# A two-stage graph network kernel: default rows spread out, two operands moved to PSUM, GpSimd's setup reordered

### What is the reference?

```python
edge_index = stack([src, dst])
h = maximum(layernorm(x), 0)
# two graph convolutions over the sorted edges
a = relu(segment_sum((h @ W1)[src], dst, N) + b1)
x = x + segment_sum((a @ W2)[src], dst, N) + b2
# aggregation over the incoming edges: mean, min, max, standard deviation
h = maximum(layernorm(x), 0)
m = concat([h[dst], h[src], edge_attr @ W_e + b_e]) @ W_pre + b_pre
deg  = clip(segment_sum(1, dst), 1)
mean = segment_sum(m, dst) / deg
var  = segment_sum(m * m, dst) / deg - mean * mean
std  = sqrt(relu(var) + 1e-5)
agg  = concat([mean, segment_min(m), segment_max(m), std])   # 0 without edges
out  = concat([h, agg, agg * log(deg + 1) / avg_log, agg * avg_log / log(deg + 1)])
x = x + (out @ W_post + b_post) @ W_lin + b_lin
```

### Which lines change?

- The one default row becomes 128 rows, eight rows apart, one for each partition that a node's slot is computed on; all 1024 rows behind the edges' rows are written with `relu(b1)` and `b2`, and `b1row` and `b1relu` now cover 128 partitions. `behind` holds `DEFAULT + 1 + 8 p` on partition p.
- `b2`, which VectorE adds to the node rows in `bias`, is copied into PSUM once and read from there.
- The squares of the means and the variance are kept in PSUM, in the bank of the transposed sums (`pM2`), and no longer in the SBUF buffer `m2`. TensorE's `back` waits for `var_ready` and stands last in its loop; ScalarE's `means_out` stands ahead of `inputs`, and VectorE's `spread_in`, `spread` and ScalarE's `spread_root` run one step earlier.
- GpSimd makes its tables of positions ahead of the identity, and the load of the first indices is split in two, so that the first gathers wait for the first group's indices alone.
- GpSimd waits at its end for all its transfers and then issues `dma_reset`.

```diff
-        hop1 = nc.dram_tensor("hop1", (EP + 1, D), F32).ap()
-        hop2 = nc.dram_tensor("hop2", (EP + 1, D), F32).ap()
+        hop1 = nc.dram_tensor("hop1", (EP + P * APART, D), F32).ap()
+        hop2 = nc.dram_tensor("hop2", (EP + P * APART, D), F32).ap()
...
+        pB = ps[:, 7, 0:D]
+        pM2 = pR.rearrange("p (k f) -> p k f", f=P)[:, :, 0:D]
...
-                sp.dma_start(first_idx[:, :, :], dst[0:2 * ROWS].rearrange("(g p k) -> p g k", p=P, k=TILES)).then_inc(
-                    s_first, 16)
+                firsts = dst[0:2 * ROWS].rearrange("(g p k) -> p g k", p=P, k=TILES)
+                sp.dma_start(first_idx[:, 0, :], firsts[:, 0, :]).then_inc(s_first, 16)
+                sp.dma_start(first_idx[:, 1:, :], firsts[:, 1:, :]).then_inc(s_firsts, 16)
...
             pool.memset(ident[:, :], 0.0).then_inc(s_ident0, 1)
+            pool.iota(iota_hi[:, :], pattern=[[1, COLS]], base=0, channel_multiplier=0,
+                      allow_small_or_imprecise_dtypes=True).then_inc(s_iota, 1)
+            pool.iota(behind[:, :], pattern=[[0, 1]], base=DEFAULT + 1, channel_multiplier=APART,
+                      allow_small_or_imprecise_dtypes=True)
+            pool.iota(bins[:, :], pattern=[[1, BINS]], base=1, channel_multiplier=0,
+                      allow_small_or_imprecise_dtypes=True).then_inc(s_iota, 1)
             pool.wait_ge(s_ident0, 1)
             pool.wait_ge(s_init, 2)
             pool.affine_select(out=ident[:, :], ...
-            pool.iota(iota_hi[:, :], ...
             pool.affine_select(out=upper[:, :], ...
-            pool.iota(bins[:, :], ...
...
+                    if n == 0 and t == TILES:
+                        pool.wait_ge(s_firsts, 16)
+                        settle(pool)
...
+            for k in range(3):
+                pool.wait_ge(results_scattered[k], 16 * all_ends(k) + 64 * sum(groups_in(b) for b in range(k, EB, 3)))
+            for n in range(Y_N):
+                pool.wait_ge(hop2_gathered[n], 16 * all_sources(n) + 64 * len(range(n, G, Y_N)))
+            pool.dma_reset()
...
             def back(j):
                 pe.wait_ge(sums_scanned, j + 1)
-                need(pe, moments_read, j)
+                need(pe, var_ready, j)
...
-                    act.dma_start(hop1[DEFAULT:DEFAULT + 1, :], b1relu[:, :]).then_inc(s_def, 16)
-                    act.dma_start(hop2[DEFAULT:DEFAULT + 1, :], b2all[0:1, :]).then_inc(s_def, 16)
+                    apart = lambda hop: hop[DEFAULT:DEFAULT + P * APART].rearrange("(p s) f -> p s f", s=APART)
+                    every = lambda t: t[:, :].rearrange("p (o f) -> p o f", o=1).to_broadcast([P, APART, D])
+                    act.dma_start(apart(hop1), every(b1relu)).then_inc(s_def, 16)
+                    act.dma_start(apart(hop2), every(b2all)).then_inc(s_def, 16)
...
-                need(act, var_ready, j - 1)
-                A(m2[j % 2][:, :, :], ms[j % 2][:, :, 0:D], ACT.Square).then_inc(moments_read, 1)
+                A(pM2, ms[j % 2][:, :, 0:D], ACT.Square).then_inc(moments_read, 1)
...
+                if 4 <= i < G + 4:
+                    means_out(i - 4)
                 if 2 <= i < G + 2:
                     inputs(i - 2)
...
-                if 5 <= i < G + 5:
-                    spread_root(i - 5)
+                if 4 <= i < G + 4:
+                    spread_root(i - 4)
...
-            link(V.scalar_tensor_tensor(base1[:, :], base0[:, :], -1.0 - DEFAULT, ps[:, 2, 0:NB], ALU.add, ALU.add))
+            dve.wait_ge(s_iota, 2)
+            link(V.scalar_tensor_tensor(base1[:, :], base0[:, :], behind[:, :], ps[:, 2, 0:NB], ALU.subtract, ALU.add))
...
-            link(V.tensor_scalar(slot_t[:, :], within[:, :], float(DEFAULT), None, ALU.add))
+            link(V.tensor_scalar(slot_t[:, :], within[:, :], behind[:, :], -1.0, ALU.add, ALU.add))
...
-                V.tensor_tensor(dx, dx, b2all[:, :].rearrange("p (o f) -> p o f", o=1).to_broadcast([P, TILES, D]),
+                V.tensor_tensor(dx, dx, pB.rearrange("p (o f) -> p o f", o=1).to_broadcast([P, TILES, D]),
                                 ALU.add).then_inc(biased, 1)
...
-                V.tensor_tensor(m2[j % 2][:, :, :], ms[j % 2][:, :, D:2 * D], m2[j % 2][:, :, :],
-                                ALU.subtract).then_inc(var_in, 1)
+                V.tensor_tensor(pM2, ms[j % 2][:, :, D:2 * D], pM2, ALU.subtract).then_inc(var_in, 1)
...
-                V.tensor_scalar(var[j % 2][:, :, :], m2[j % 2][:, :, :], 0.0, EPS, ALU.max, ALU.add).then_inc(var_ready, 1)
+                V.tensor_scalar(var[j % 2][:, :, :], pM2, 0.0, EPS, ALU.max, ALU.add).then_inc(var_ready, 1)
```

More of the change, by code:

```diff
@@ L22 @@
 ETAIL = (E - (G - 1) * GROUP) // TILES
+APART = 8
 DEFAULT = EP
@@ L130, in gnn @@
         w2 = sb("w2", [D + 1, D])
-        b1row = sb("b1row", [1, D])
-        b1relu = sb("b1relu", [1, D])
+        b1row = sb("b1row", [P, D])
+        b1relu = sb("b1relu", [P, D])
         b2all = sb("b2all", [P, D])
@@ L218, in gnn @@
         ms = [a2(f"ms_{n}", [P, TILES, 2 * D]) for n in range(2)]
-        m2 = [a2(f"m2_{n}", [P, TILES, D]) for n in range(2)]
         var = [a2(f"var_{n}", [P, TILES, D]) for n in range(2)]
@@ L257, in gnn @@
         carry_col = a4("carry_col", [R, 1])
+        behind = a4("behind", [P, 1])
         ps = ctx.enter_context(nc.psum_tensor("ps", [P, 8, 512], F32))
@@ L267, in gnn @@
         s_ident0, s_ident, s_iota = sem("identity_cleared"), sem("identity_set"), sem("positions_set")
-        s_first, s_ld, s_wld = sem("first_ends_loaded"), sem("edges_loaded"), sem("weights_loaded")
+        s_first, s_firsts, s_ld, s_wld = sem("first_ends_loaded"), sem("next_ends_loaded"), sem("edges_loaded"), sem("weights_loaded")
         s_key, s_keyT, s_keys = sem("node_keys"), sem("node_keys_turned"), sem("node_keys_kept")
@@ L364, in gnn @@
         wloads = [(w1[0:D, :], W1), (w1[D:D + 1, :], row(b1)), (w2[0:D, :], W2), (w2[D:D + 1, :], row(b2)),
-                  (b1row[:, :], row(b1)), (b2all[:, :], row(b2).to_broadcast([P, D])),
+                  (b1row[:, :], row(b1).to_broadcast([P, D])), (b2all[:, :], row(b2).to_broadcast([P, D])),
                   (we[:, :], W_e), (be_col[:, :], col(b_e)),
@@ L541, in _ @@
                                pattern=[[-1, P]], channel_multiplier=1).then_inc(s_ident, 1)
-            pool.iota(iota_hi[:, :], pattern=[[1, COLS]], base=0, channel_multiplier=0,
-                      allow_small_or_imprecise_dtypes=True).then_inc(s_iota, 1)
             pool.affine_select(out=upper[:, :], in_=ones[:, 0:P], compare_op=ALU.is_ge, fill=0.0, base=0,
                                pattern=[[1, P]], channel_multiplier=-1).then_inc(s_ident, 1)
-            pool.iota(bins[:, :], pattern=[[1, BINS]], base=1, channel_multiplier=0,
-                      allow_small_or_imprecise_dtypes=True).then_inc(s_iota, 1)
             def gather(dest, table, index, done):
@@ L802, in _ @@
                     finals(i - 6)
-                if 3 <= i < G + 3:
-                    back(i - 3)
                 if 2 <= i < G + 2:
@@ L808, in _ @@
                     spread(i - 5)
+                if 3 <= i < G + 3:
+                    back(i - 3)
         @block.scalar
@@ L963, in _ @@
                     normal3(i - 1)
-                if 4 <= i < G + 4:
-                    means_out(i - 4)
                 if i < G:
                     root3(i)
-                if 5 <= i < G + 5:
-                    spread_root(i - 5)
+                if 4 <= i < G + 4:
+                    spread_root(i - 4)
         @block.vector
@@ L1215, in node_results @@
                     dense_ready, 1)
+            link(V.tensor_copy(pB, b2all[:, :]))
             bias(0)
@@ L1328, in _ @@
                     scan_extremes(i - 3)
-                if 5 <= i < G + 5:
-                    spread_in(i - 5)
+                if 4 <= i < G + 4:
+                    spread_in(i - 4)
                 if i < G:
                     moments3(i)
-                if 5 <= i < G + 5:
-                    spread(i - 5)
+                if 4 <= i < G + 4:
+                    spread(i - 4)
                 if i >= 6:
```

### Where does the old version spend its time?

One profiled execution on the slowest core, in us unless ns is written; L12 is line 12 of the kernel. 1 busy time (PEld: TensorE's weight loads), 2 busy tenths in 40 slices (PEclk: granted clock), 3 DMA queues, 4 the chain that ended last, 5 costly groups with the idle time before them and its releaser, 6 DMA issues.

```text
span 2511.8 us, 36572 instructions
## 1 busy us (share of the span) xinstructions
PE 1979.5 (79%) x8910; PEld 1519.9 (61%) x8910; DVE 1670.5 (67%) x7418; ACT 1279.1 (51%) x3671; POOL 1897.5 (76%) x1969
## 2 busy tenths in 40 slices
PE   3999100999999974973998975999998889898885
PEld 1222100877777754762887863788876767676774
DVE  5999312777777753652665646888886767777673
ACT  0000331766677752431454535777775666676661
POOL 7777777777777777777777767777777777777776
PEclk9999555555555555555555557999998989898988
DMA  6422994454444454789999957545653434343310
GB/s 138 125 55 52 361 389 131 132 145 144 141 140 141 141 151 68 122 127 118 127 129 105 130 129 107 110 108 119 122 124 78 121 84 115 84 115 84 77 35 18
DMA packets 234286, 310.21 MB, mean 124 GB/s; under 512 B 118646, under 2 KB 161821, under 8 KB 234076
## 3 DMA queue, kind: packets, MB, share of 16 engines
q0 software_dynamic: 62720, 61.82, 24.7%
q1 hardware_dynamic: 134144, 194.46, 23.6%
q10 hardware_dynamic: 37212, 51.61, 6.1%
HBM read 194.23 MB, written 116.23 MB: 124 GB/s over the span
## 4 chain that ended last, share of the span: by engine, by line
POOL 38%; issue 18%; DMA 17%; PE 10%; DVE 9%; ACT 4%; SPq 2%; ACTq 1%; POOLq 1%; DVEq 0%
POOL out_dram L554 13%; DMA out_dram<-XD 13%; POOL Y L550 12%; POOL XS L550 11%; PE ps L640 6%; DVE hot_hi L1034 5%; DVE hot_lo L1033 2%; PE ps L723 2%; POOL xdrow L550 2%; ACT h L878 1%; DMA XS<-xaug_d,src_i 1%; ACT hd L918 1%; DMA ei<-in_src_dram 1%; ACT cat L918 1%; PE ps L725 1%
## 5 line engine op out<-in xcount | busy, mean ns | idle before, releaser
L554 POOL DMA_INDIRECT out_dram<-xdrow,sidx_i x392 | 389.7, 994 | 119.5 <-issue 118.6
L550 POOL DMA_INDIRECT Y<-hop,slots_i x392 | 374.5, 955 | 124.4 <-issue 123.5
L550 POOL DMA_INDIRECT XS<-xaug_d,src_i x392 | 376.7, 961 | 119.5 <-issue 117.1
L550 POOL DMA_INDIRECT XS<-hop,slots_i x392 | 374.5, 955 | 119.9 <-issue 113.1
L550 POOL DMA_INDIRECT xdrow<-in_x_dram,dst_i x360 | 349.0, 969 | 109.8 <-issue 109.5
L640 PEld LDWEIGHTS ps<-w,S 65*128 65x128 f32 x1568 | 385.0, 330 | 5.8 <-DVE S L1208 5.7
L640 PE MATMUL ps<-w,S 65*128 65x64 f32 x1568 | 383.2, 426 | 3.5 <-DVE S L1208 3.3
L1208 DVE TENSOR_TENSOR_SCAN S<-kp,S,ps 64x512 f32<-64x512 bf16 x194 | 244.6, 1261 | 121.8 <-PE ps L725 121.7
L878 ACT ACTIVATE h<-XD,shift,rstd 128x64 f32<-128x64 f32 x784 | 278.8, 428 | 0.0
L640 PE MATMUL ps<-f_xn,r 128*128 128x192 f32 x784 | 259.3, 412 | 4.0 <-DVE t L1308 3.3
L640 PE MATMUL ps<-w_pair,dT 128*128 128x128 f32 x784 | 239.5, 461 | 0.0
(11 more groups left out here) (227 smaller groups left out, 4005.8 us busy)
## 6 DMA issues: line engine op xcount, KB each, us to landing
xaug_d<-xa ACTq DMA_DIRECT2D x48, 520.0 KB, 10.8
XD<-in_x_dram SPq DMA_DIRECT2D x48, 512.0 KB, 5.2
hop<-zb SPq DMA_DIRECT2D x48, 512.0 KB, 4.1
out_dram<-XD SPq DMA_DIRECT2D x48, 512.0 KB
masks<-masks_d SPq DMA_DIRECT2D x24, 1024.0 KB
xl<-in_x_dram ACTq DMA_DIRECT2D x36, 512.0 KB, 9.6
xsrc_d<-XS SPq DMA_DIRECT2D x24, 520.0 KB, 5.0
XSb<-xsrc_d SPq DMA_DIRECT2D x24, 520.0 KB
```

The lines of the kernel that those rows point to most:

```text
L550: pool.indirect_dma_start(dest, None, table, bass.IndirectOffsetOnAxis(ap=index.bitcast(U32), axis=0)).then_inc(done, 16)
L554: pool.indirect_dma_start(table, bass.IndirectOffsetOnAxis(ap=index.bitcast(U32), axis=0), source, None, bounds_check=N - 1, oob_is_err=Fa ...
```

### What were the times without the change?

| What | Value |
|---|---|
| Time, median of 3 runs (lowest, highest) | 2504.83 us (2504.07, 2508.64) |
| The profiled execution's own time, and its span | 2513.84 us, 2511.8 us |
| GpSimd (POOL) busy | 1897.5 us, 76% of the span |
| PE, DVE, ACT busy | 79%, 67%, 51% |
| GpSimd's first gather starts | 3.97 us |
| GpSimd's last scatter starts, and takes | 2501.36 us, 0.97 us |
| DMA engines' busy share and rate, 455 to 700 us (gathers from `xaug_d`) | 0.50, 144 GB/s |
| The same, 1200 to 1460 us (gathers from `hop1`) | 0.94, 123 GB/s |
| TensorE's granted clock in those two stretches | 0.50 in both |

### Did it help?

The edit saved 0.88% of the run time.

The changed kernel takes 2486.05 us (median of 4 runs, 2484.6 to 2487.46) beside 2506.73 us for the kernel before (4 runs, 2504.07 to 2510.06). The ratio is 0.9912, 95% interval 0.9895 to 0.993: 0.9% faster. The prediction's 2496 us was in the right direction and its range of 2488 to 2506 us missed the time.

What follows compares the result with a forecast made beforehand. The prediction took GpSimd's list of 1960 indexed transfers to bound the kernel. From 2504.8 us it took 0.9 (start), 5 (wait) and 4 (PSUM operands) and added 1 (reset): 2496 us, range 2488 to 2506.

Steps and rivals of the forecast that it cites:

- That GpSimd's list bounds the kernel: Whole span: GpSimd's 1960 indexed transfers bound it, so only an earlier start, shorter transfers or removed waits count.
- The reset priced at +1 us: Kernel's end: GpSimd's extra waits overlap SyncE's, and the reset itself, which has no profile row, adds 1 us.
- The prediction's strongest rival: Kernel's end: the reset drains the rings, costing 15 us or more, total 2511 us; chance of slower 0.12.
- 4 us for operands in PSUM: Gathers and scatters: some 25 us lengthening put down to VectorE on SBUF; three operations partly moved save 4 us.
- The new order of TensorE and ScalarE: Per step: hidden, since VectorE's step of about 8.7 us is shorter than GpSimd's 10.2 us for eight transfers.
- 5 us for the wait ahead of the hop2 gathers: Ahead of the hop2 gathers: spreading default rows lowers DMA load and brings back 5 of a 5.2 us wait.
- 0.9 us at the start: GpSimd's start: position tables made first fill its 1.31 us idle before the identity, worth about 0.9 us.

### Why was the prediction right in direction and too small?

The main cause of the measured 20.7 us (2506.73 to 2486.05) is in two parts of the change, each about as large: the reset, which shortens the end behind GpSimd's instruction list, and `b2` read from PSUM, which shortens the gathers in the list. The reset alone made the kernel before 8.7 us faster (2508.51 to 2499.84), and without it the changed kernel was 9.3 us slower. `b2` in PSUM alone gave 8.1 us (to 2500.38). The third part is the spreading of the default rows, and its worth depends on what stands beside it: alone it gave 2.4 us (not clear of noise) in one comparison and 5.8 in another, and with all else changed it gave 12.0 us (2496.56 to 2484.57).

- **That GpSimd's list bounds the kernel: right.** Its 1960 transfers stand 1.25 to 1.28 us apart in both traces, but for lengthened ones and a few waits, and nearly every difference between them lies in that list or in its two ends.
- **The reset priced at +1 us: wrong, and the largest miss, of 9.7 us.** The prediction took the 9.5 us behind the last scatter as given and asked only what a reset would add. Those 9.5 us were a single DRAIN of GpSimd at the end of the block: it ended at 2511.6 us, 9.2 us after the last scatter, while all other engines were done by 2503.7. After the reset, which took 0.29 us, it took 0.04. With the waits kept and the reset taken out it took 9.2 us although every transfer had landed. Why the DRAIN is short after a reset no trace shows. The prediction's strongest rival, a reset that costs 15 us in full view, had the sign of this term wrong in the same way.
- **4 us for operands in PSUM: right mechanism, half the size.** The prediction saw some 25 us of lengthened transfers (its own quietest transfers and the page's means give about 31) and shared them out by the number of VectorE's operations taken off SBUF. The trace shows whom those of the second stage belong to: all 55 clearly lengthened gathers overlap the add of `b2`, one of VectorE's few operations there with two inputs in SBUF. With `b2` in PSUM none is left, and the mean falls from 961 and 955 ns to 944. The two stretches of 392 gathers became 6.9 and 5.0 us shorter between the two profiled executions; in three other traces with `b2` in SBUF they were 8.2 to 10.6 us above the changed kernel's in sum. The Trainium skill, "GPSIMD Engine Reference", section "Key points", says that GpSimd shares its SBUF interfaces with VectorE, with contention against VectorE's instructions in a 2-port mode or with two SBUF inputs. On two SBUF inputs the trace agrees: the same add with one input in PSUM lengthened none of the 32 gathers that it met in the same way. What the trace adds is the moment: an add that began 0.03 to 0.23 us ahead of a gather's start lengthened it every time (55 of 55), by 0.18 us in the mean, and one that began more than 0.1 us inside a gather never did (0 of 114).
- **The variance in PSUM: nothing that can be told.** The third stage went from 1003.0 to 1002.3 us. Before, the variance's step was at hand in 17 of 42 lengthened transfers there; after, in none, but the add of the gathered `hop2` rows, still with two SBUF inputs, was at hand in 49 of 53, where it had been in 21 of 42. Fewer causes did not make fewer collisions. That VectorE's step is in phase with the gathers that it waits for may be the reason; no run tests it. The new order of TensorE and ScalarE is hidden, as forecast: VectorE's usual step fell from 8.7 to 8.0 us, and GpSimd's third stage stayed as it was.
- **5 us for the wait ahead of the hop2 gathers: right in place; the size is no fixed term.** The prediction took back 5 of the 5.2 us for which GpSimd waits there, since many gathers read one default row. The DMA engines' share from 1200 to 1460 us fell from 0.94 to 0.39 and the wait went. But it is a maximum of two ends and no term of a sum: GpSimd's list would have arrived at about 1494 us before and arrived at 1480.7 after, while with one default row the hop2 gathers began between 1486 and 1501 us in four traces, each time behind a wait of 0.9 to 17.3 us, and at 1520.6 us in a fifth on another chip. So a single row takes back what the other parts gain ahead of that point: with all else changed and one row, the kernel took 2496.56 us against 2484.57, which is more than the 8.1 us of `b2` in PSUM. On that other chip it was 2524.79 us, no better than the kernel before there (2527.61).
- **0.9 us at the start: wrong mechanism, 0.6 us measured.** The prediction had the first gather start earlier because the tables of positions fill GpSimd's idle time ahead of the identity. They did fill it, but they did not set the start: the last table was done 0.93 us sooner (3.71 to 2.78 us), and the first gather started only 0.59 us sooner (3.97 to 3.38). It started 0.87 to 0.89 us behind the end of GpSimd's wait for the first indices in every trace, and with the load split in two that wait ended 0.59 us sooner (3.09 to 2.50 us). That the size came near was luck. The load was split and the tables moved in the same change, and no run has one without the other. An estimate from these times: had the tables stayed where they were, done at 3.71 us, they would have held the gather beyond 3.38 us.

Where the prediction summed -0.9 - 5 - 4 + 1, the parts measured alone are -0.6 - 2.4 - 8.1 - 8.7, that is -19.8 us against 20.7 measured. That they add up so well is in part chance. In a later group of runs the same two kernels stood 27.7 us apart (2512.23 to 2484.57), and the spread rows alone gave 5.8 us there. The changed kernel moved by 1.5 us between the groups, the kernel before by 5.5.

### What carries over to other kernels?

When one engine's instruction list bounds a kernel, look up what fills the time behind its last instruction, too: it can be a DRAIN of 9 us that nothing but the program's end waits for. Where GpSimd issues indirect transfers, find which of VectorE's instructions overlap the long ones, and when they start relative to the transfer, before sharing out the excess; moving one of two SBUF inputs of the right one to PSUM cost one small copy here. A default row that many gathers read is a load on the DMA engines that a list bound elsewhere hides until something else gets faster, so remove both together. And ask of the first instruction of a list not only what runs before it, but when its own input lands.

### What was not expected of the hardware?

- GpSimd's DRAIN at the end of the block took 9.2 us after 1960 indirect transfers with all of them landed, and 0.04 us right after a reset of 0.29 us.
- Gathers of which some 61% (an estimate: a node's chance of no edge among 50,000 drawn over 100,000 nodes) read one and the same 256-byte row kept the 16 DMA engines busy for 0.94 of the time at 123 GB/s; over 128 rows, 2 KB apart, 0.39 at 110 GB/s. The software queue's share of the span fell from 24.7% to 12.1%.
- How much that costs differed between executions and between two chips: the kernel before took 2508.5 and 2512.2 us in two groups of runs on one chip and 2527.6 on another, while the kernels with spread rows stayed close together: the changed one took 2486.1 and 2484.6 us in two groups, and its form with the variance in SBUF 2492.3 on the other chip.
- A gather that met an add of two SBUF inputs at its start ended 0.81 to 0.83 us behind the add's end, in all 187 lengthened gathers of four traces, whatever the length of the overlap; an undisturbed gather takes 0.94 us in all.
